# One middle stage: router, expert choice and first expert weights in one block

**Profiler page.** The page is one execution under the profiler, slowest core; times in us unless marked ns, Lnnn a source line. Parts: engine busy times, 40 slices in busy tenths (PEclk is TensorE's granted clock), DMA queues, the critical chain, the costliest instruction groups (busy, mean ns, idle before and its releaser), DMA issues. The chain is left out here.

```text
span 1268.2 us, 20248 instructions
## 1 busy us (share of the span) xinstructions
PE 1125.1 (89%) x6999; PEld 984.5 (78%) x6999; DVE 836.5 (66%) x2108; ACT 692.3 (55%) x1432; POOL 821.9 (65%) x848
## 2 busy tenths in 40 slices
PE   3899999999999999999999985017999999999995
PEld 2788888878878888888888852015999999999994
DVE  4777787787887877877877743775564555554421
ACT  4566656666656666666576631103554554654641
POOL 3797887887887987978977810014664654754425
PEclk9999999999999999999999997557999999999998
DMA  5000100100100100101100013004433523523213
GB/s 186 1 18 1 38 30 1 42 26 1 43 25 25 39 5 34 34 1 38 30 1 34 18 34 108 1 7 129 118 69 72 129 54 85 130 38 98 33 18 34
DMA packets 42209, 58.08 MB, mean 46 GB/s; under 512 B 8896, under 2 KB 34944, under 8 KB 41984
## 3 DMA queue, kind: packets, MB, share of 16 engines
q0 software_dynamic: 13824, 21.24, 9.3%
q1 hardware_dynamic: 28288, 35.58, 8.4%
HBM read 35.71 MB, written 16.91 MB: 41 GB/s over the span
## 5 line engine op out<-in xcount | busy, mean ns | idle before, releaser
L1149 DVE TENSOR_TENSOR hT_lo<-hid,hT_hi 128x512 fp32r<-128x512 f32 x128 | 89.0, 696 | 178.8 <-ACT hT_hi L1267 178.8
L198 POOL TENSOR_SCALAR prob<-prob,row_inv 128x512 f32<-128x512 f32 (+3 forms) x256 | 135.4, 541 | 69.2 <-DVE row_inv L418 67.5
L1265 ACT ACTIVATE hid<-up,b_e 128x512 f32<-128x512 f32 x128 | 88.1, 688 | 154.9 <-PE up L1332 143.7
L272 ACT ACTIVATE prob<-prob,row_min 128x512 f32<-128x512 f32 (+3 forms) x256 | 142.4, 556 | 40.2 <-DVE row_min L411 39.3
L973 POOL DMA_INDIRECT got<-routed_rows,tokens x64 | 85.8, 1341 | 106.1 <-DVE tokens L1143 86.6
L354 DVE TENSOR_TENSOR pT_lo<-bank,pT_hi 128x384 fp32r<-128x384 f32 (+1 forms) x192 | 114.4, 596 | 42.4 <-ACT pT_hi L254 42.4
L984 POOL TENSOR_SCALAR y<-y,gate 128x256 f32<-128x256 f32 x64 | 34.0, 543 | 134.8 <-issue 134.0
L993 POOL DMA_INDIRECT out<-y,tokens x64 | 104.8, 1638 | 17.2 <-issue 14.8
L411 DVE CUSTOM_DVE_ANT_0 prob<-bank,mask_row 128x512 f32<-128x512 f32 (+3 forms) x256 | 114.2, 483 | 0.0
L206 POOL TENSOR_TENSOR q_sin<-q_sin,rope_t 128x512 f32<-128x512 f32 x64 | 82.5, 1289 | 44.7 <-ACT q_sin L296 43.2
L600 PE MATMUL bank<-ident,prob 128*128 128x128 f32 x640 | 101.7, 273 | 5.6 <-POOL prob L198 5.6
(11 more groups left out here) (195 smaller groups left out, 3828.3 us busy)
## 6 DMA issues: line engine op xcount, KB each, us to landing
raw<-in_w SPq DMA_DIRECT2D x16, 1024.0 KB, 8.0
emb_res<-emb SPq DMA_DIRECT2D x8, 512.0 KB, 3.7
out<-h SPq DMA_DIRECT2D x8, 512.0 KB, 2.9
routed_rows<-x SPq DMA_DIRECT2D x8, 512.0 KB, 3.2
x<-in_wq SPq DMA_DIRECT2D x1, 1024.0 KB, 5.2
x<-in_wk SPq DMA_DIRECT2D x1, 1024.0 KB, 4.9
x<-in_wv SPq DMA_DIRECT2D x1, 1024.0 KB, 7.1
x<-in_wo SPq DMA_DIRECT2D x1, 1024.0 KB, 10.1
```

Source lines behind the costliest of these rows:

```text
L198: nc.gpsimd.tensor_scalar(pr, pr, row_inv[:, h % 2, k:k + 1], 1.0, ALU.mult, ALU.mult).then_inc(s["norm_done"], 1)
L272: nc.scalar.activation(pr, pr, ACT.Exp, bias=row_min[:, h % 2, k:k + 1], scale=-1.0, accum_out=row_sum[:, h % 2, k:k + 1]).then_inc(s["exp ...
L1149: nc.vector.tensor_tensor(out, in_, hi.bitcast(F32), ALU.subtract)\
L1265: nc.scalar.activation(hid[:, t % 2, :], up_ps[t % 2][:], ACT.Gelu, bias=bias)
```

**Timings so far.**

| | before |
|---|---|
| median of 3 runs (lowest to highest) | 1266.8 us (1266.45 to 1269.58) |
| profiled execution: time, span | 1270.0 us, 1268.2 us |
| PE, PEld busy | 1125.1 us (89%), 984.5 us (78%) |
| DVE, ACT, POOL busy | 836.5 us (66%), 692.3 us (55%), 821.9 us (65%) |
| router's first instruction (POOL, memset of r_neg_half) | 749.14 us |
| search, first instruction (DVE, cand) | 786.23 us |
| first expert matmul (PE, up) | 866.20 us |

**Computes.**

```python
h = take(weight, ids)                       # 4096 tokens x 256
h = h + attention(layernorm(h))             # 8 sequences of 512 tokens, 8 heads of 128
xt = layernorm(h).reshape(N, D)             # N = 4096, D = 256
scores = softmax(xt @ Wr, axis=-1)          # E = 8 experts
G, idx = top_k(scores.T, k)                 # k = N * 2 / E = 1024 tokens for each expert
X_in = xt[idx]
hid = gelu(einsum('ekd,edh->ekh', X_in, W1) + b1[:, None, :])   # 256 -> 1024
X_e = einsum('ekh,ehd->ekd', hid, W2) + b2[:, None, :]          # 1024 -> 256
out = zeros((N, D)).at[idx.reshape(-1)].add((G[..., None] * X_e).reshape(E * k, D))
result = h + out
```

**Patch.** The router and the experts become one block, `build_middle`, with one set of buffers; tensors of the experts' stage are placed in memory that the router's input `x2` or nothing yet needs. The load of the first expert's weights is the third transfer of the block, and the load of `b2` comes later. ACT and DVE make the first weights' high and low parts in four pieces between the router's groups. The other constants are made there too. The scores go to the search ahead of the copy that is stored to memory. The search holds each expert in one column of values (16 partitions of 256 tokens), not in two halves; its 15 rounds are written out rather than looped, with the step values of all rounds prepared by GpSimd. Attention and the eight experts' own loop are as before, apart from the count of one semaphore. The diff, cut to its core (the router's other instructions move over unchanged):

```diff
-def build_router(nc, a, ident, h2, x2, wr, score, score_rows, shared):
-
+def build_middle(nc, a, ident, h2, x2, wr, score, score_rows, shared):
...
+        r_xT = [y[i][:].rearrange("p (k t) m -> p k (t m)", k=KT) for i in range(2)]
+        r_lT = [hid[0:E, i, :] for i in range(2)]
+        r_x_ps = y_ps
+        r_lT_ps = [up_ps[i][0:E, :] for i in range(2)]
+        r_l_ps = l_ps[:, 0:NB * E].rearrange("p (b e) -> p b e", e=E)
...
             load(0)
+            sp.wait_ge(s["x2_ready"], NB)
+            sp.dma_start(a["rows"].rearrange("(b p) m -> p b m", p=P)[:, NB - TB:NB, 0:M],
+                         x2[:, NB - TB:NB, :]).then_inc(s["x2_out"], 16)
+            sp.wait_ge(s["r_score"], 2)
+            sp.dma_start(a["rows"].rearrange("(b p) m -> p b m", p=P)[:, :, M:ROW],
+                         score_rows[:]).then_inc(s["score_out"], 16)
+            sp.wait_ge(s["r_tr"], 2 * NG)
+            sp.wait_ge(s["x2_out"], 16 * B)
+            sp.dma_start(b2, a["b2"].rearrange("(o e) m -> o e m", o=1).to_broadcast([P, E, M]))\
+                .then_inc(s["b2_in"], 16)
...
+            for r in range(ITERATIONS):
+                for k in range(3):
+                    nc.gpsimd.memset(step_bits[:, r, k:k + 1], (k + 1) << (28 - 2 * r))\
+                        .then_inc(s["c_const"], 1)
...
+            def first_low(which, half):
+
+                raw, w = ((raw1, w1), (raw2, w2))[which]
+                n = (KT, DT)[which] // 2
+                rows = slice(half * n, (half + 1) * n)
+                dve.wait_ge(s["w_hi0"], 2 * which + half + 1)
+                last = nc.vector.tensor_tensor(w[0][1][:, rows, :], raw[:, rows, :],
+                                               w[0][0][:, rows, :].bitcast(F32), ALU.subtract)
+                if half:
+                    last.then_inc(s["w_lo2"], 1)
...
+            for g in range(2, NG):
+                copy_half(g)
+                if g == 2:
+                    dve.wait_ge(s["c_in"], 32)
+                    dve.wait_ge(s["c_const"], 2)
+                    nc.vector.tensor_scalar(own_i[:], tok_i[:], 4, None, ALU.logical_shift_right)
+                    nc.vector.tensor_copy(tok_no[:], tok_i[:])
+                    chained(nc.vector.tensor_copy(expert_f[:],
+                                                  expert_i[:].rearrange("p e j -> p (e j)")))
+                    chained(nc.vector.tensor_copy(own_f[:], own_i[:]))
+                    chained(nc.vector.tensor_scalar(expert_f[:], expert_f[:], own_f[:, 0:1], None,
+                                                    ALU.is_equal))
+                    nc.vector.tensor_copy(groups[:, 0, :], expert_f[:])
+                    nc.vector.tensor_tensor(groups[:, 1, :], expert_f[:], groups_f[:, 1, :], ALU.mult)\
+                        .then_inc(s["c_groups"], 1)
+                if g == 3:
+                    dve.wait_ge(s["b1_tr"], 1)
+                    nc.vector.tensor_copy(b1[:], x_ps[:, 0:E * DT]).then_inc(s["b1_ready"], 1)
+                if g == 4:
+                    dve.wait_ge(s["c_const"], 6 + 3 * ITERATIONS)
+                    nc.vector.tensor_copy(iota32[:], iota_i[:])
+                    chained(nc.vector.tensor_copy(blk_no[:], blk_i[:]))
+                if g >= 4:
+                    first_low((g - 4) // 2, g % 2)
...
+            nc.vector.tensor_tensor(score[:].rearrange("p e b -> p b e"), logit[:],
+                                    total_e[:].unsqueeze(2).to_broadcast([P, NB, E]), ALU.mult)\
+                .then_inc(s["r_score"], 1)
...
-            nc.vector.tensor_copy(scoreT[:].rearrange("p g t -> p (g t)"), x_ps[:, 0:EH * P])
-            dve.wait_ge(s["c_in"], 32)
-            chained(nc.vector.tensor_copy(groups[:], groups_f[:]))
-            dve.wait_ge(s["b1_tr"], 1)
-            nc.vector.tensor_copy(b1[:], l_ps[:, 0:E * DT]).then_inc(s["b1_ready"], 1)
-
-
-
-
-            with dve.Fori(0, ITERATIONS) as r:
-                dve.wait_ge(s["l_chain"], r * 4 + 1)
-                nc.vector.tensor_tensor(cand[:], step_bits[:],
-                                        least[:].unsqueeze(1).to_broadcast([P, 3, EH]),
-                                        ALU.bitwise_or).then_inc(s["l_chain"], 1)
-                dve.wait_ge(s["l_chain"], r * 4 + 2)
-                with nc.allow_low_precision(reason="counts up to 128 are exact in bfloat16"):
+            nc.vector.tensor_copy(scoreT[:], x_ps[:, 0:2 * P]).then_inc(s["s_step"], 1)
+            for r in range(ITERATIONS):
+                dve.wait_ge(s["s_step"], 4 * r + 1)
+                nc.vector.tensor_tensor(cand[:], step_bits[:, r, :], least[:].to_broadcast([P, 3]),
+                                        ALU.bitwise_or).then_inc(s["s_step"], 1)
+                dve.wait_ge(s["s_step"], 4 * r + 2)
+                with nc.allow_low_precision(reason="counts up to 256 are exact in bfloat16"):
                     for k in range(3):
-                        for g in range(EH):
-                            last = nc.vector.tensor_scalar(
-                                hits[:, k, g, :], scoreT[:, g, :],
-                                cand[:, k, g:g + 1].bitcast(F32), None, ALU.is_ge, ALU.add,
-                                accum_out=count_bf[:, k, g:g + 1])
+                        last = nc.vector.tensor_scalar(hits[:, k, :], scoreT[:],
+                                                       cand[:, k:k + 1].bitcast(F32), None,
+                                                       ALU.is_ge, ALU.add,
+                                                       accum_out=count_bf[:, k:k + 1])
                 last.then_inc(s["counted"], 1)
-                nc.vector.tensor_scalar(step_bits[:], step_bits[:], 2, None,
-                                        ALU.logical_shift_right)
                 dve.wait_ge(s["totalled"], r + 1)
-                for g in range(EH):
-                    last = nc.vector.tensor_scalar(
-                        enough[:, :, g], l_ps[:, 0:3 * EH].rearrange("p (k g) -> p k g", g=EH)[:, :, g],
-                        float(TOPK), None, ALU.is_ge, ALU.add, accum_out=steps[:, g:g + 1])
-                last.then_inc(s["l_chain"], 1)
-                dve.wait_ge(s["l_chain"], r * 4 + 3)
-                nc.vector.tensor_tensor(steps_i[:], steps[:], step_f[:], ALU.mult)\
-                    .then_inc(s["l_chain"], 1)
-                dve.wait_ge(s["l_chain"], r * 4 + 4)
-                nc.vector.tensor_scalar(step_f[:], step_f[:], 0.25, None, ALU.mult)
+                nc.vector.tensor_scalar(enough[:], l_ps[:, 0:3], float(TOPK), None, ALU.is_ge, ALU.add,
+                                        accum_out=steps[:]).then_inc(s["s_step"], 1)
+                dve.wait_ge(s["s_step"], 4 * r + 3)
+                nc.vector.tensor_scalar(steps_i[:], steps[:], float(1 << (28 - 2 * r)), None, ALU.mult)\
+                    .then_inc(s["s_step"], 1)
+                dve.wait_ge(s["s_step"], 4 * r + 4)
                 nc.vector.tensor_tensor(least[:], least[:], steps_i[:], ALU.bitwise_or)\
-                    .then_inc(s["l_chain"], 1)
-            dve.wait_ge(s["l_chain"], ITERATIONS * 4 + 1)
+                    .then_inc(s["s_step"], 1)
+            dve.wait_ge(s["s_step"], 4 * ITERATIONS + 1)
...
-                chained(nc.vector.tensor_copy(base[:], l_ps[:, 0:EH]))
-                for g in range(EH):
-                    last = nc.vector.tensor_tensor_scan(rank[:, g, :], all_ones[:], marks[:, g, :],
-                                                        base[:, g:g + 1], ALU.mult, ALU.add)
-                chained(last)
-
-
+                chained(nc.vector.tensor_copy(base[:], l_ps[:, 0:1]))
+                chained(nc.vector.tensor_tensor_scan(rank[:].rearrange("p c t -> p (c t)"), all_ones[:],
+                                                     marks, base[:, 0:1], ALU.mult, ALU.add))
...
             write_list(1, 1)
-            split_weights(0, 0, 0)
-            split_weights(0, 0, 1)
             for f in range(2):
...
+            def first_high(which, half):
+
+                raw, w = ((raw1, w1), (raw2, w2))[which]
+                n = (KT, DT)[which] // 2
+                rows = slice(half * n, (half + 1) * n)
+                act.wait_ge(s["raw_in"], 32)
+                hi_of(w[0][0][:, rows, :], raw[:, rows, :], "w_hi0")
+
+            for g in range(NG + 1):
+                if g < NG:
+                    act.wait_ge(s["r_tr"], 2 * g + 1)
+                    if g >= 2:
+                        act.wait_ge(s["r_logitsT"], g - 1)
+                    nc.scalar.activation(r_xT[g % 2][:, 0, :], r_x_ps[g % 2][0][:], ACT.Copy)\
+                        .then_inc(s["r_copy0"], 1)
+                if g >= 1:
+                    u = g - 1
+                    act.wait_ge(s["r_logitsT"], u + 1)
+                    if u >= 2:
+                        act.wait_ge(s["r_logits_done"], u - 1)
+                    nc.scalar.activation(r_lT[u % 2], r_lT_ps[u % 2], ACT.Copy)\
```

(192 more changed lines are left out.)

59 lines of the change are left out of this document (27 added, 32 removed).

**Effect.** New time over old: 0.983, so faster.

The kernel after takes 1245.65 us (median of 4 runs, 1245.61 to 1245.86), against 1266.62 us before (median of 4 runs, 1266.42 to 1269.58): a ratio of 0.983, 95% interval 0.9818 to 0.9842, so 21.0 us less.

The account below looks back on a forecast made before the run. The prediction took one serial chain between attention and the first expert matmul to set the time, with PE nearly idle. Savings of 5.0 + 13.3 + 0.6 + 1.8 = 20.7 us gave 1246.1 us; predicted 1246, range 1242.5 to 1250.

Parts of the forecast that it names:

- four savings: Between attention and the first expert matmul: 5.0 + 13.3 + 0.6 + 1.8 = 20.7 us off.
- The chain sets the end: Router, search, token list, gather, split set the time; the PE-bound experts' loop is unchanged, so each microsecond off counts.
- The search: Search's 15 rounds: 3.27 us each falls to 2.38, by three longer counts and less loop work; 13.3 us off.
- Marks and ranks: In the chain's search part, ranks and marks as single instructions save 0.6 us.
- Before the search: Router to search: 4.5 us and about 1 us more saved, 0.5 us taken back; net 5.0 us.
- the constants' wait and work: Before the search, DVE waits 3.79 us for constants' transfers, then casts and copies them; removing this saves 4.5 us.
- the block boundary: Between router and search: leaving it out and sending the scores first is worth about 1 us more.
- The 0.5 us taken back: In the router: allowance for ACT's possible wait for the weights' landing and one more transpose, 0.5 us.
- The weights' split: Before the first expert matmul: low parts, 4.50 us, leave DVE, but transposed rows come late from ACT; 1.8 us off.
- The strongest way to a slower kernel: In the search: written-out rounds cost DVE and PE instruction fetches, 1.6 us more a round, about 1270 us; slower 0.02.

**Why the prediction was right.**

The prediction was 1246 us, by a sum of four savings (20.7 us) on one serial chain; measured were 1245.65 us and 21.0 us. The main cause is the search for each expert's 1024th score: it fell from 49.9 to 36.2 us, 13.8 of the 21.0 us. The kernel before with the new search alone took 1253.18 us, against 1268.21 us for the kernel before in the same turns, and by the stretches of the traces the search, the marks and the ranks together took 14.3 us less. That the total agrees to within half a microsecond is partly luck: the median of the kernel before was 1266.62 us in one set of runs and 1268.21 us in another.

- **The chain sets the end, and PE's experts' loop behind it doesn't change.** Right. From the first expert matmul to the end it takes 402.0 us before and 402.2 us after, and the same in all variants; what came off the chain came off the end.
- **The search, 13.3 us predicted, 13.7 us measured for the rounds.** Right, a round of 2.38 us predicted and 2.36 us measured. Writing out the rounds, which spares 0.34 us at each turn of the loop, gave 5.2 us of it (44.7 us for the search with that alone). One column of 256 values for each expert, not two of 128, the second threshold test that went with it, and the dropped halving of the step gave the other 8.6 us. The new layout pays through the number of instructions, not of elements, of which there are 768 a partition in each round either way: a count over 128 elements took 0.27 us and one over 256 took 0.40, so by a straight line through the two an estimated 0.13 us of each is there whatever its length. The Trainium skill, in "VectorE: DVE Perf Modes", the section on the TRN2 errata, says that instructions of VectorE that read SBUF lose a fixed time each, not a constant factor, so that small operands lose the most in proportion. The trace agrees in that there is a fixed part, with those two numbers; how much of it is this loss no run here shows.
- **Marks and ranks, 0.6 us.** Right: from the end of the rounds to the first token list it took 15.95 us before and 15.34 us after.
- **Before the search, 5.0 us net: 4.5 us for the constants' wait and work, about 1 us for the block boundary and for sending the scores first, less 0.5 us for what moves into the router.** Right in the sum, and the parts were close. Compared with an undisturbed router (35.06 us to the search, in the kernel before with only its rounds written out) the kernel after takes 30.06 us. Along the chain of these two traces, the wait and work between the laid-out scores and the search went from 4.1 us to nothing, the way from the first multiply that makes scores to the laid-out scores went from 2.8 to 1.7 us, and the router up to that multiply grew by 0.2 us. The 0.5 us taken back was thus too much: ACT's first piece of the split followed its copy without a wait for the weights, and with DVE's pieces out of the router the way to the search stayed at 30.06 us. The first two parts overlap, so what one of them is worth depends on the other. With the constants' transfers and their work put back behind the scores, and the boundary still gone, the way to the search was 34.68 us, 4.6 us more than 30.06 and at most 0.4 us less than with the boundary: DVE then waited longer for the transfers (4.35 us against 3.44), which took up nearly all that the boundary had cost. The 1.1 us of the boundary and the scores' order are read from the traces; no run had the boundary with early constants.
- **The weights' split, 1.8 of its 4.5 us.** Right: with DVE's part of the split (the low parts) put back behind the second token list the way from the first token list to the first matmul grew by 1.6 us (13.36 to 14.98). The rest of it had been hidden behind the gather and the transposes.
- **The strongest way to a slower kernel, that written-out rounds pay for instruction fetches.** It didn't happen: with only the rounds written out a round took 2.92 us, the longest 2.97, against 3.27 us in the loop, and the kernel took 1262.34 us, against 1268.21 us for the kernel before in the same turns.

The two profiles by themselves would have shown 24.3 us. Most of what goes beyond the medians' difference belongs to the execution of before that was profiled: 1.6 us in unchanged attention, and 2.0 us on the way to the search, of which 1.6 in the router, where the granted clock was 0.50 for some 3 us, and 0.4 in a longer wait for the constants. Without these the stretches give 20.7 us. Reading the medians and the stretches together keeps them out of the change's account.

**What to carry to other kernels.**

On a serial chain of small instructions count instructions and turns of the loop before elements: two half-width instructions made into one full-width one, a step value prepared rather than halved in the chain, and a loop of 15 turns written out took 13.8 us off 49.9. Work that stands on such a chain is worth only what outlasts the wait beside it: of 4.5 us of splitting 1.6 counted, and a block boundary ahead of a wait for a transfer counted 0.4 at most while the wait stood, where its stretch of the chain was 1.1 us shorter without it. So of two overlapping costs, say which is removed first before giving either a price. And where two profiles are compared, cut them at the same instructions and look first at the stretches with the same code, since the chip's own variation (here 2 us) shows itself there.

**What the runs showed of the hardware.**

- **The clock at the start and after a pause differs between runs of the same code.** The attention stage is the same in all six traces, yet the router behind it started between 747.56 and 749.51 us. In the stretch from 20 to 60 us the granted clock was 0.96 in the two traces with the early end and 0.91 in the other four. The window of the kernel after in that stretch (length, then busy us and count of PE, PEld, DVE, ACT and POOL, granted clock, DMA share, GB/s):

```profile
20.00:60.00 40.00, 32.71 (x150) 25.90 (x149) 28.58 (x55) 21.56 (x46) 27.93 (x27) 0.96 0.05 18
```

and that of the kernel before:

```profile
20.00:60.00 40.00, 33.42 (x141) 26.12 (x140) 27.74 (x54) 20.59 (x44) 26.98 (x27) 0.91 0.05 17
```

After the pause of 2.3 us between attention and router the clock stayed at 1.00 in five traces and fell to 0.50 for some 3 us in that of before. A difference of 2 us between the spans of two single profiles therefore says nothing of a change. Why the clock differs is open.
- **A turn of a hardware loop in a chain between two engines cost 0.34 us** (0.53 us from a round's last to the next round's first DVE instruction, against 0.19 us written out). How it divides was not measured.
- **The transfer issued behind the scores' store takes SyncE long.** The store of the score rows is 4096 pieces of 32 bytes. The load of the group matrices took 1.70 us to issue behind that store in the kernel before, 2.13 us there in the kernel after with the constants put back, and 0.34 us at the router's start in the kernel after. The three issues, in this order:

```profile
780.23 1.70 SPq L936 DMA_DIRECT2D groups_f<-in_groups  x1
...
777.06 2.13 SPq L822 DMA_DIRECT2D groups_f<-in_groups  x1
...
747.56 0.34 SPq L815 DMA_DIRECT2D groups_f<-in_groups  x1
```

  The load of the bias rows was issued only after it. So part of the old wait for the constants, by an estimate from these rows some 1.4 us, was their place in the queue. That the small pieces are the reason was not tested.
